# Whole row maxima transposed, pairs post-processed one step earlier, and wider fillers in the late steps

## The chip, the cores and the metric

The kernel runs on all 8 cores of one Trainium2 chip; every core runs the same program on its own share of the tokens. The time is the device time of the slowest core in microseconds (us). The engines are TensorE (PE; its weight loads are listed as PEld), VectorE (DVE), ScalarE (ACT), GpSimd (POOL) and SyncE (SP), which here only issues DMAs. They run side by side and wait for each other on semaphores; each engine works off its own list of instructions in order.

## The reference

For 8 batches of 512 tokens with 128 channels: a layer norm with a modulation computed from `c`, a causal attention with 16 heads in a latent space of 64, a gated residual, a second modulated layer norm, and then a gated recurrence that runs over the *batches* one after the other, again with a gated residual:

```python
mod = (_silu(L0_c) @ L0_wmod).reshape(8, 6, 1, -1)       # sa, ca, ga, sb, cb, gb
h = _layernorm(x) * (1 + ca) + sa
attn = einsum('bhql,bkl->bhqk', q_lat, c_kv) / sqrt(hs)  # causal mask, softmax over k
x = x + ga * y                                           # ga, gb: sign kept, size at least 0.25
h = _layernorm(x) * (1 + cb) + sb
def step(c, xt):                                         # one step for each batch
    ft = sigmoid(xt @ wf.T + c @ uf.T + bf); it = sigmoid(xt @ wi.T + c @ ui.T + bi)
    gt = tanh(xt @ wc.T + c @ uc.T + bc)
    return ft * c + it * gt, None
c_final, _ = lax.scan(step, c0, h)
x = x + gb * tanh(einsum('tbi,oi->tbo', h, wo) + c_final @ uo.T + bo)
```

## The kernel before

Core number r owns the tokens r, r+8, r+16, ... of every batch: 64 queries for each of 8 batches. It computes keys and values of all 512 tokens of a batch by itself.

The work is a software pipeline over **steps** s = -4 to 7 that is written out by hand, one list for each engine (`step(s)` and `last_step()` for PE, and a loop over `SLOTS` for the others). No scheduler moves anything. In step s the kernel works on several batches at once:

- batch s+4: the normalised tokens are transposed (`turn`), modulated by ACT into `hT`, and multiplied into keys, values and queries. ACT copies the high parts of keys and queries, DVE subtracts to get the low parts (`low_keys`, `low_queries`); keys go through DRAM into `Kst`, and POOL multiplies queries by the head mask into `Qst` (`stack_queries`, line 292, b = s+3).
- batch s+2: the **row maxima**. PE makes eight blocks of scores in `psA` (`row_scores`, called A(0) to A(7)), two buffers in turn; DVE reduces each block to one column of `bm` (`reduce`, line 503). A(i) waits for the reduce of block i-2, and over a step's edge A(1) waits for the reduce of block 7 of the batch before.
- batch s+1: the maxima are negated and split into a high and a low part by two small DVE instructions (`negate`, lines 512 and 514), transposed by PE in the next step (`turn_maxima`, line 812), copied by ACT to `nmT` and moved by one DMA into the two extra rows of `Qst`. The extra rows of `Kst` hold 1.0, so that the product adds the negated maximum.
- batch s: the scores themselves, five blocks in `psB` (`scores(s, 0..4)`), each followed by an exponential on ACT (line 378).
- batch s-1: the weighted sum (`weigh`, 64 small matmuls into `psY`), and a copy of the result by ACT (`copy_y`, line 393).

Two batches form a pair (group); batches 6 and 7 are groups of their own (`GROUPS`). A pair's **post-processing** is: `turn_y` (four transposes, line 865), DVE `invert`, `scale`, `residual`, `norm_stats2` (lines 522 to 555), the inverse square root on POOL (`power2`, line 300), DVE `norm_apply2` (line 563), `turn2` on PE (line 873), ACT `modulate2` (line 401), then on PE `gate_biases`, `gate_inputs` and for each batch `gate_state` (line 903), ACT `gate_act` (line 409) and DVE `update` (lines 570 to 576). `post_of(s)` and `gates_in(s)` say in which step a pair's two halves stand: before, the first half (up to the statistics) of pair k stands in step 2k+3 and the second half (from `norm_apply2` on) in step 2k+4. The gates of a batch need the state of the batch before, so the updates form a chain.

`split_biases` (lines 589 to 606) cuts the biases into three bf16 parts on DVE, one piece at the end of each of the steps 0, 1 and 2. `keep_clock_late` and `keep_clock_early` are matmuls of no use to the result ("fillers"): they multiply the constant tile `share`.

POOL's list in a step is: `stack_queries(s+3)`, then the normalisation of batch s+5, then `power2` of the pair of that step. ACT's and DVE's lists can be read below.

## Time and profile before

| | before |
|---|---|
| time, median of 3 runs | 145.54 us (145.23 to 145.58) |
| time of the profiled execution | 145.92 us |
| its span on the slowest core (core 1) | 143.7 us |
| spans of the eight cores | 141.2 to 143.7 us |
| PE busy | 120.6 us (84% of the span) |
| DVE busy | 89.8 us (63%) |
| ACT busy | 56.1 us (39%) |
| POOL busy | 47.8 us (33%) |
| chain that ended last | PE 58%, DVE 25%, issue 5%, ACT 5%, DMA 5% |

The profile's line of TensorE's granted clock, in 40 slices of 3.6 us, reads

```profile
PEclk9999999779999999999999998579999999999555
```

(9 is the full 2.4 GHz; the other level is 1.2 GHz, and a slice can hold both). It is low in three places: near 37 us, near 90 us, and in the last 10 us. "Busy" counts overlapping instructions once, so that the sum of the durations of single rows can be larger than the time between them; where a stretch matters, the time from the start of one instruction to the start of the next is the safer number. The time is 2.2 us longer than the span.

### The profile page before, as it was taken

How to read it: one execution, taken by the hardware profiler on the slowest of the kernel's cores; microseconds unless marked ns; L12 is line 12 of the kernel's file. 1: busy time of each engine (PE TensorE's matmuls, PEld its weight loads, DVE VectorE, ACT ScalarE, POOL GpSimd, SP SyncE). 2: the span in 40 equal slices, each digit the busy share in tenths (PEclk: the TensorE clock that was granted, in tenths of full speed). 3: DMA queues.
4: the chain of work that ended last, by engine and by line, in shares of the span. 5: the costliest groups of instructions: out<-in, count | busy, mean ns of one | idle time of the engine just before them, and what ended most of it. 6: DMA issues, size and time to landing. Idle time of an engine off the chain costs nothing.

```text
span 143.7 us, 3271 instructions; the slowest of 8 cores (141.2 to 143.7 us)
## 1 busy us (share of the span) xinstructions
PE 120.6 (84%) x1210; PEld 95.1 (66%) x1210; DVE 89.8 (63%) x360; ACT 56.1 (39%) x120; POOL 47.8 (33%) x45
## 2 busy tenths in 40 slices
PE   7589896799697998989989965899996999995880
PEld 2156593777465685876876962798884889684750
DVE  6647439329797989959968759635876014665023
ACT  2101235153241665464465551235445465421111
POOL 8491643945829176364372005000001000111000
PEclk9999999779999999999999998579999999999555
DMA  3993058846796764538138308000000000000002
GB/s 101 215 318 116 2 178 222 281 137 140 218 213 188 175 193 153 115 146 193 33 146 215 143 14 219 3 5 0 2 7 0 7 0 7 0 0 0 5 0 73
DMA packets 8032, 15.03 MB, mean 105 GB/s; under 512 B 784, under 2 KB 1488, under 8 KB 8016
## 3 DMA queue, kind: packets, MB, share of 16 engines
q1 hardware_dynamic: 7440, 13.27, 32.5%
q10 hardware_dynamic: 576, 1.55, 4.3%
q8 instruction: 10, 0.16, 0.5%
q14 instruction: 6, 0.05, 0.1%
HBM read 10.30 MB, written 4.46 MB: 103 GB/s over the span
## 4 chain that ended last, share of the span: by engine, by line
PE 58%; DVE 25%; issue 5%; ACT 5%; DMA 5%; SPq 0%; DVEq 0%
PE psM L755 17%; PE psB L755 12%; PE psY L755 9%; PE psA L755 7%; DVE psA L503 7%; DMA W<-w 5%; PE psG L755 3%; PE psG L903 3%; DVE nmp L512 2%; DVE Qn L494 2%; PE psB L903 2%; DVE xn L612 2%; ACT Qn L360 2%; DVE bm L503 1%; PE psM L765 1%
## 5 line engine op out<-in xcount | busy, mean ns | idle before, releaser
L503 DVE CUSTOM_DVE_ANT_0 psA<-psA,causal_a 128x256 f32<-128x256 f32 x64 | 35.5, 569 | 12.8 <-PE psA L755 12.5
L378 ACT ACTIVATE P<-psB 128x512 f32<-128x512 f32 x40 | 23.8, 597 | 23.1 <-PE psB L755 22.9
L755 PE MATMUL psA<-Kst,Qst 96*128 96x256 f32 x64 | 25.4, 427 | 6.8 <-DVE bm L503 6.6
L755 PE MATMUL psB<-Qst,Kst 98*128 98x256 f32 (+3 forms) x128 | 24.2, 303 | 0.0
L755 PEld LDWEIGHTS psB<-Qst,Kst 98*128 98x128 f32 x128 | 18.5, 197 | 2.4 <-issue 1.2
L755 PEld LDWEIGHTS psA<-Kst,Qst 96*128 96x128 f32 x64 | 12.4, 197 | 10.4 <-DVE bm L503 9.7
L300 POOL TENSOR_TENSOR rstd<-varp,expo 128x1 f32<-128x1 f32 (+1 forms) x5 | 2.7, 544 | 49.6 <-DVE varp L555 49.6
L270 POOL TENSOR_TENSOR rstd<-varp,expo 128x4 f32<-128x4 f32 x8 | 8.1, 1012 | 27.3 <-DVE varp L484 27.3
L292 POOL TENSOR_TENSOR Qst<-Qn,W 96x1024 fp32r<-96x1024 f32 x8 | 15.1, 1890 | 4.4 <-PE psB L755 2.3
L755 PE MATMUL psY<-share 96*128 96x256 bf16 (+1 forms) x38 | 11.7, 383 | 1.0 <-POOL share L265 1.0
L755 PE MATMUL psY<-P,Va 128*32 128x32 f32 (+3 forms) x512 | 12.4, 248 | 0.0
L755 PE MATMUL psM<-share 96*128 96x192 bf16 (+1 forms) x48 | 12.1, 262 | 0.0
L755 PEld LDWEIGHTS psY<-P,Va 128*32 128x32 f32 x512 | 10.5, 117 | 1.7 <-issue 0.8
L755 PE MATMUL psB<-causal_b,ident_b 128*128 128x128 bf16 (+2 forms) x48 | 10.7, 250 | 0.0
L338 ACT ACTIVATE hT<-psM,modc 128x512 f32<-128x512 f32 x8 | 6.2, 777 | 11.5 <-PE psM L765 11.5
L755 PE MATMUL psM<-hT,WK 128*128 128x512 f32 x16 | 9.7, 693 | 1.1 <-ACT hT L338 1.1
L570 DVE SCALAR_TENSOR_TENSOR uu<-G,state 128x64 f32<-128x64 f32 x8 | 1.8, 224 | 14.2 <-ACT G L409 14.2
L755 PE MATMUL psM<-hT,WQ 128*96 128x64 f32 x64 | 9.4, 305 | 1.4 <-DVE Kn L488 1.4
L755 PEld LDWEIGHTS psM<-WV,hT 128*128 128x128 f32 x64 | 9.3, 209 | 1.8 <-issue 1.5
L494 DVE TENSOR_TENSOR Qn<-psM,Qn 32x256 fp32r<-32x256 f32 x8 | 3.4, 422 | 10.0 <-ACT Qn L360 10.0
L755 PEld LDWEIGHTS psM<-hT,WQ 128*96 128x96 f32 x64 | 8.1, 191 | 2.1 <-DVE Kn L488 2.1
L755 PE MATMUL psM<-WV,hT 128*128 128x128 f32 x64 | 9.3, 293 | 0.0
(125 smaller groups left out, 200.8 us busy)
## 6 DMA issues: line engine op xcount, KB each, us to landing
Kst<-scratch SPq DMA_DIRECT2D x24, 256.0 KB, 4.2
scratch<-Kn SPq DMA_DIRECT2D x8, 512.0 KB, 3.6
X<-xk SPq DMA_DIRECT2D x8, 256.0 KB, 4.5
W<-w ACTq DMA_DIRECT2D x1, 768.0 KB, 10.4
W<-w ACTq DMA_DIRECT2D x1, 384.0 KB, 6.1
XO<-xo SPq DMA_DIRECT2D x1, 256.0 KB, 4.7
out<-XO SPq DMA_DIRECT2D x2, 128.0 KB, 1.8
W<-w ACTq DMA_DIRECT2D x1, 199.0 KB, 4.7
```

Source lines behind the costliest of these rows:

```text
L270: pool.tensor_tensor(rstd[:, b % 2], varp[:, b % 2], expo[:, :], ALU.pow).then_inc(S["rstd1"], 1)
L292: pool.tensor_tensor(Qst[b % KBUF][0:STACK].rearrange("p g (j h q) -> p (g j) h q", j=NT, h=HG), q.unsqueeze(2).to_broadcast([STACK, n, HG ...
L300: pool.tensor_tensor(rstd2[p], varp2[p], expo[p, 0:1], ALU.pow).then_inc(S["rstd2_done"], 1)
L338: act.activation(hT[:, b % 2], psM[:, 0], ACT.Identity, bias=modc[:, 0, b:b + 1], scale=modc[:, 1, b:b + 1]).then_inc(S["h_done"], 1)
L360: act.activation(Qn[:, b % 2], psM[0:STACK, 1, 0:NG * TQ], ACT.Copy).then_inc(S["q_high"], 1)
L378: act.activation(P[b % 2][:, i], psB[:, (B_ITEMS * b + i) % 2], ACT.Exp, scale=SCALE)\
L494: dve.tensor_tensor(Qn[r, b % 2], psM[r, 1, 0:NG * TQ], Qn[r, b % 2].bitcast(f32), ALU.subtract)\
L503: dve.tensor_tensor_reduce(o, o, causal_a[:, 512 - n:512], 1.0, LOWEST, ALU.add, ALU.max, bm[:, b % 2, i:i + 1]).then_inc(S["a_reduced"], 1)
L512: dve.tensor_scalar(nmp[:, j, 0:A_ITEMS], bm[:, j], -1.0, None, ALU.mult).then_inc(S["nm_done"], 1)
L612: last = dve.tensor_scalar(xn[:, 0, t], X[:, 0, t], mv[:, 0, t, 0:1], rstd[:, 0, t:t + 1], ALU.subtract, ALU.mult)
L755: return pe.matmul(o, l, r, start=start, stop=stop)
L903: last = pe.matmul(gates_of(b)[:, j], w(name), state[:, :], start=False, stop=stop and j == 2, skip_group_check=second)
```

## The change

1. *Maxima.* The two `negate` instructions on DVE and the tile `nmp` are gone. PE transposes `bm` as it is (8 columns in place of 16), as soon as the eighth reduce is done. ACT copies the 8 x 128 result to `mxh` (the high part), and one new DVE instruction, `low_maxima`, subtracts it from PSUM into `mxl`. It stands between `stats1` and the third reduce of the step. SP issues two DMAs of one row each in place of one of two rows, and the second waits for `low_maxima`. The extra rows of `Kst` hold -1.0.
2. *Post-processing.* `post_of` and `gates_in` put every pair one step earlier: the first half in step 2k+2 (with the pair's last `weigh`) and the second half in step 2k+3. ACT's `copy_y` moves ahead of the third exponential. The last step is rewritten on PE, ACT and DVE. The gates of batch 6 move from `psB` to `psA`.
3. *Fillers.* `share` has 128 rows in place of 96. In steps 4 to 6 each of the 13 fillers has 384 columns in place of 192. In the last step there are 3 of 256 columns, four of 512 ahead of the last gates and four of 512 ahead of `turn2(4)`.

```diff
         def post_of(s):
-            return (s - 3) // 2 if s >= 3 and s % 2 else None
-        def gates_in(s):
-            return (s - 4) // 2 if s >= 4 and s % 2 == 0 else None
+            return (s - 2) // 2 if s >= 2 and s % 2 == 0 else None
+        def gates_in(s):
+            return (s - 3) // 2 if s >= 3 and s % 2 else None
...
-                act.activation(nmT[:, b % 2], psM[0:2 * A_ITEMS, 0, 0:128], ACT.Copy).then_inc(S["nm_copied"], 1)
+                act.activation(mxh[:, b % 2], psM[0:A_ITEMS, 0, 0:128], ACT.Copy).then_inc(S["mx_high"], 1)
...
+                if has(s - 1):
+                    copy_y(s - 1)
                 if gk is not None:
                     modulate2(gk)
...
-            def negate(b):
...
+            def low_maxima(b):
+                dve.wait_ge(S["mx_high"], b + 1)
+                dve.tensor_tensor(mxl[:, b % 2], psM[0:A_ITEMS, 0, 0:128], mxh[:, b % 2].bitcast(f32), ALU.subtract)\
+                    .then_inc(S["mx_low"], 1)
...
                 if has(s + 5):
                     stats1(s + 5)
+                if has(s + 1):
+                    low_maxima(s + 1)
                 maxima(2, 3)
...
                 maxima(7, 8)
-                if has(s + 2):
-                    negate(s + 2)
...
-            update(3)
-            invert(2)
-            scale(2)
-            residual(2)
-            norm_stats2(2)
             norm_apply2(2)
             invert(3)
             scale(3)
             residual(3)
             norm_stats2(3)
+            update(4)
             norm_apply2(3)
+            update(5)
             invert(4)
             scale(4)
-            update(4)
             residual(4)
             norm_stats2(4)
-            update(5)
+            update(6)
             norm_apply2(4)
-            update(6)
             update(7)
...
-                pe.wait_ge(S["nm_done"], 2 * b + 2)
+                pe.wait_ge(S["a_reduced"], A_ITEMS * (b + 1))
...
-                        keep_clock_late(192)
+                        keep_clock_late(384)
```

**Where instructions stand.** DVE at the edge between steps 2 and 3, before: the last reduce of batch 4 (line 503), the two negations, the third piece of the biases (lines 603 and 606), and the first reduce of the next step.

```order
L494 TENSOR_TENSOR Qn<-psM,Qn 32x256
L503 ISA psA,bm<-psA,causal_a 128x512
L503 ISA bm 128x1
L503 ISA psA,bm<-psA,causal_a 128x256
L503 ISA bm 128x1
L503 ISA psA,bm<-psA,causal_a 128x512
L503 ISA bm 128x1
L512 TENSOR_SCALAR nmp<-bm 128x8
L514 SCALAR_TENSOR_TENSOR nmp<-bm,nmp 128x8
L603 TENSOR_TENSOR bias_rest<-bias_rest,bias_parts 32x512
L606 CAST bias_parts<-bias_rest 32x512
L503 ISA psA,bm<-psA,causal_a 128x256
```

Now (the reduce is line 506, the biases are lines 600 and 603):

```order
L495 TENSOR_TENSOR Qn<-psM,Qn 32x256
L519 RECIPROCAL rden<-psG 128x16
L532 TENSOR_TENSOR y<-psG,rden 128x8x8 x2
L506 ISA psA,bm<-psA,causal_a 128x512
L506 ISA bm 128x1
...
L548 BN_STATS stat2<-XO 128x6
L550 BN_AGGR mv2<-stat2 128x2
L552 TENSOR_SCALAR varp2<-mv2 128x1
L506 ISA psA,bm<-psA,causal_a 128x512
L506 ISA bm 128x1
L600 TENSOR_TENSOR bias_rest<-bias_rest,bias_parts 32x512
L603 CAST bias_parts<-bias_rest 32x512
L506 ISA psA,bm<-psA,causal_a 128x256
```

The first half of pair 0 has come into this place, the negations are gone, and the bias piece follows at once on the last reduce.

POOL, the end of its list, before: the last two instructions that stack queries (line 292) have the first `power2` (line 300) between them.

```order
L292 TENSOR_TENSOR Qst<-Qn,W 96x1024
L300 TENSOR_TENSOR rstd<-varp,expo 128x1
L292 TENSOR_TENSOR Qst<-Qn,W 96x1024
L300 TENSOR_TENSOR rstd<-varp,expo 128x1 x2
L300 TENSOR_TENSOR rstd<-varp,expo 64x1 x2
```

Now:

```order
L302 TENSOR_TENSOR rstd<-varp,expo 128x1
L294 TENSOR_TENSOR Qst<-Qn,W 96x1024 x2
L302 TENSOR_TENSOR rstd<-varp,expo 128x1 x2
L302 TENSOR_TENSOR rstd<-varp,expo 64x1 x2
```

The first `power2` now stands ahead of the stacking of batch 6, and nothing stands between the stackings of batches 6 and 7.

PE in the last step, before, from the transposes of batch 6's result (the first row) to the last gates:

```order
L865 MATMUL psA<-W,Y 128x128 x4
L755 MATMUL psM<-share 128x256
L903 MATMUL psG<-state,W 128x64 x3
L755 MATMUL psM<-share 128x256
L873 MATMUL psA<-W,xn2 128x64
...
L903 MATMUL psB<-state,W 128x64 x3
L903 MATMUL psB<-state,W 128x64 x3
L873 MATMUL psA<-W,xn2 128x64
L755 MATMUL psB<-h2T,W 128x64 x3
```

Now, from the transposes of batch 7's result on:

```order
L856 MATMUL psA<-W,Y 128x128 x4
L894 MATMUL psA<-state,W 128x64 x3
L747 MATMUL psM<-share 128x512 x4
L747 MATMUL psB<-share,bias_parts 128x64 x3
L747 MATMUL psM<-bias_parts,share 128x256
L747 MATMUL psM<-W,h2T 128x128
L894 MATMUL psB<-state,W 128x64 x3
L747 MATMUL psB<-share 128x512 x4
L864 MATMUL psA<-W,xn2 128x64
L747 MATMUL psB<-h2T,W 128x64 x3
```

One chain of gates (batch 6) stands between the last transposes and the last pair of gates where three stood, and eight wide fillers have come in.

## Rows read from the trace of the kernel before

**Rows 1.** Stretches: length, busy PE, PEld, DVE, ACT, POOL, granted clock, DMA share, GB/s
```profile
75.80:86.50 10.70, 9.44 (x121) 7.66 (x120) 7.58 (x25) 5.77 (x12) 0.70 (x1) 1.00 0.45 132
86.50:99.70 13.20, 11.25 (x126) 9.31 (x126) 7.78 (x25) 4.13 (x10) 2.41 (x2) 0.74 0.22 54
99.70:107.80 8.10, 8.02 (x120) 6.80 (x120) 6.26 (x28) 3.85 (x9) 0.00 (x0) 1.00 0.01 4
107.80:116.10 8.30, 6.82 (x117) 6.06 (x117) 2.53 (x13) 4.18 (x10) 0.55 (x1) 1.00 0.01 3
116.10:141.50 25.40, 20.60 (x248) 16.69 (x245) 11.25 (x47) 7.97 (x19) 1.61 (x3) 0.83 0.01 2
```

**Rows 2.** Timeline at the edge of steps 3 and 4: start, length, engine, instruction, [idle before]
```profile
87.65 0.56 POOL L300 TENSOR_TENSOR rstd<-varp,expo 128x1 f32<-128x1 f32 x1 [11.15 <-DVE varp L555]
88.17 1.89 POOL L292 TENSOR_TENSOR Qst<-Qn,W 96x1024 fp32r<-96x1024 f32 x1
88.27 1.82 DVE L512 TENSOR_SCALAR nmp<-bm 128x8 fp32r<-128x8 f32 x1
90.34 0.09 PEld L812 LDWEIGHTS psM<-W,nmp 128*16 128x16 f32 x1 [1.77 <-DVE nmp L514]
```

**Rows 3.** Line 512 over the whole run, min/median/max ns
```profile
L512 DVE TENSOR_SCALAR nmp<-bm x8: 171/172/1819, 38.6 to 109.5; 128x8 fp32r<-128x8 f32 x8
```

**Rows 4.** Chain that ended last, steps 4 and 5: start, us, what
```profile
91.92 2.29 PE psY L755 x64
102.74 1.25 PE psY L755 x64
```

**Rows 5.** Timeline, PE at two other idles ahead of reduces
```profile
37.00 0.76 PE L755 MATMUL psA<-Kst,Qst 96*128 96x512 f32 x1 [1.04 <-DVE bm L503]
109.90 0.28 PE L812 MATMUL psM<-W,nmp 128*16 128x128 f32 x1 [1.35 <-DVE nmp L514]
```

**Rows 6.** Timeline at the edge of steps 2 and 3
```profile
76.85 0.68 DVE L603 TENSOR_TENSOR bias_rest<-bias_rest,bias_parts 32x512 f32<-32x512 f32 x1
77.56 0.42 DVE L606 CAST bias_parts<-bias_rest 32x512 bf16<-32x512 f32 x1
78.60 0.38 PE L755 MATMUL psA<-Kst,Qst 96*128 96x256 f32 x1
```

**Rows 7.** Timeline at 20 us, a DVE and a POOL instruction at the same time
```profile
20.33 1.89 POOL L292 TENSOR_TENSOR Qst<-Qn,W 96x1024 fp32r<-96x1024 f32 x1 [2.10 <-DVE Qn L494]
21.39 0.87 DVE L620 TENSOR_SCALAR gsign<-gcol 128x16 f32<-128x16 f32 x1
```

**Rows 8.** Timeline in step 3: the first half of a pair
```profile
84.76 0.26 DVE L522 RECIPROCAL rden<-psG 128x16 f32<-128x16 f32 x1
85.33 0.69 DVE L503 CUSTOM_DVE_ANT_0 psA<-psA,causal_a 128x512 f32<-128x512 f32 x1
```

**Rows 9.** Chain that ended last: a pair's matmuls on PE
```profile
82.09 0.44 PE psG L865 x4
111.94 0.27 PE psG L873
112.99 1.06 PE psG L755 x9
114.63 0.64 PE psG L903 x6
```

**Rows 10.** Timeline, fillers of 192 and of 256 columns
```profile
114.39 0.25 PE L755 MATMUL psM<-share 96*128 96x192 bf16 x1
118.85 0.28 PE L755 MATMUL psM<-share 96*128 96x256 bf16 x1
```

**Rows 11.** Timeline in the last step: normalisation of a pair on DVE
```profile
120.63 0.26 DVE L522 RECIPROCAL rden<-psG 128x16 f32<-128x16 f32 x1 [1.16 <-PE psG L865]
123.46 0.35 DVE L563 TENSOR_SCALAR xn<-XO,mv,rstd 128x128 f32<-128x128 f32 x1 [0.66 <-POOL rstd L300]
```

**Rows 12.** Chain that ended last, the end of the kernel
```profile
131.08 0.90 PE psB L903 x6
135.37 1.56 PE psB L755 x6
138.05 1.24 PE psM L755 x2
141.04 0.42 DVE XO L750
```

More of the change, by code:

```diff
@@ L238, in maxima_in @@
             def maxima_in(b):
-                sp.wait_ge(S["nm_copied"], b + 1)
-                if b >= KBUF:
-                    sp.wait_ge(S["b_ready"], B_ITEMS * (b - KBUF + 1))
-                dst = Qst[b % KBUF][STACK:STACK + MAX_ROWS].bitcast(f32)
-                sp.dma_start(dst.rearrange("p g c -> p (g c)"), nmT[:, b % 2]).then_inc(m_in[b % 2], 16)
+                for i, (part, done) in enumerate(((mxh, "mx_high"), (mxl, "mx_low"))):
+                    sp.wait_ge(S[done], b + 1)
+                    if i == 0 and b >= KBUF:
+                        sp.wait_ge(S["b_ready"], B_ITEMS * (b - KBUF + 1))
+                    dst = Qst[b % KBUF][STACK + i:STACK + i + 1].bitcast(f32)
+                    sp.dma_start(dst.rearrange("p g c -> p (g c)"), part[:, b % 2].bitcast(f32))\
+                        .then_inc(m_in[b % 2], 16)
             for s in SLOTS:
@@ L318, in _ @@
                     power2(post_of(s))
-            for g in range(2, 5):
+            for g in range(3, 5):
                 power2(g)
@@ L435, in _ @@
                     high_queries(s + 4)
-                if has(s - 1):
-                    copy_y(s - 1)
                 if gk is not None:
@@ L448, in _ @@
             exp(B - 1, 1)
-            gate_act(3)
+            modulate2(2)
+            copy_y(B - 2)
             exp(B - 1, 2)
-            copy_y(B - 2)
+            gate_act(4)
             exp(B - 1, 3)
             exp(B - 1, 4)
-            modulate2(2)
-            copy_y(B - 1)
-            gate_act(4)
             modulate2(3)
             gate_act(5)
+            copy_y(B - 1)
             gate_act(6)
@@ L501, in reduce @@
                 dve.wait_ge(S["a_ready"], A_ITEMS * b + i + 1)
+                if i == 0 and b > 1:
+                    dve.wait_ge(S["mx_turned"], b - 1)
                 o = psA[:, i % 2, 0:n]
@@ L923, in keep_clock @@
                 mm(bank[:, 0:columns], share[:, :],
[L924 removed]
+                   share[:, 0:64].unsqueeze(1).to_broadcast([128, columns // 64, 64]))
             def keep_clock_early(columns):
@@ L1042, in last_step @@
                 scores(b, 0)
-                weigh(b - 1, 0, range(UNITS))
-                keep_clock_late(256)
+                turn2(2)
                 scores(b, 1)
-                finish_gates(3)
-                weigh(b - 1, 1, range(UNITS))
-                keep_clock_late(256)
+                for kb in range(NT):
+                    end = weigh(b - 1, kb, range(UNITS))
+                end.then_inc(S["pv_done"], 1)
+                gate_biases(2)
+                gate_inputs(2)
                 scores(b, 2)
-                weigh(b - 1, 2, range(UNITS))
-                weigh(b - 1, 3, range(UNITS)).then_inc(S["pv_done"], 1)
-                turn_y(2)
+                finish_gates(4)
+                turn_y(3)
                 keep_clock_late(256)
@@ L1056, in last_step @@
                 output_inputs(1)
+                scores(b, 4)
                 keep_clock_late(256)
-                scores(b, 4)
+                finish_gates(5)
+                turn2(3)
                 weigh(b, 0, range(UNITS))
-                turn_y(3)
                 weigh(b, 1, range(UNITS))
-                keep_clock_late(256)
-                turn2(2)
                 weigh(b, 2, range(UNITS))
                 weigh(b, 3, range(UNITS)).then_inc(S["pv_done"], 1)
-                gate_biases(2)
-                gate_inputs(2)
-                keep_clock_late(256)
-                turn_y(4)
-                keep_clock_late(256)
-                finish_gates(4)
-                keep_clock_late(256)
-                turn2(3)
                 gate_biases(3)
@@ L1076, in last_step @@
                 keep_clock_late(256)
-                finish_gates(5)
+                turn_y(4)
+                finish_gates(6)
+                for _ in range(4):
+                    keep_clock_late(512)
                 gate_biases(4)
                 output_inputs(2)
-                finish_gates(6)
                 gate_state(7, False)
+                for _ in range(4):
+                    keep_clock(psB[:, 1], 512)
                 turn2(4)
```

43 lines of the change are left out of this document (16 added, 27 removed).

## The prediction

> **What bounds the kernel now.** I read the spans of the cores first: five cores stand at 143.5 to 143.7 us and three 1.7 to 2.5 us lower, at about the same clock, so the program and not one core sets the time. Then the chain of waits: it is mostly PE, with DVE at each step's edge. Then I cut the span at the first scores of each step [rows 1]. PE is busy nearly all of step 5 (8.02 of 8.10 us), so that step is bound by PE's own work. Step 4 is the odd one: 13.20 us, at a mean clock of 0.74. The last stretch, 25.40 us, has 0.83.
>
> Step 4 is explained by the timeline at its edge [rows 2]. POOL's `power2` was released by the pair's variance at 87.65, so stacking the queries of batch 7 began only at 88.17; the negation that DVE issued at 88.27 took 1.82 us, and ended as POOL did. Its median is 172 ns [rows 3]: it lost 1.65 us to POOL. The same is to be seen at 21.39, where a `tensor_scalar` on 16 columns took 0.87 us and ended with POOL's instruction of 20.33 [rows 7]. During this PE sat 1.77 us idle, its clock went to the 1.2 GHz level, and the 64 weighing matmuls took 2.29 us where step 5 has 1.25 [rows 4]. With the two score groups and transposes around them this comes to 1.75 us (1.04 for the weighing, an estimate of 0.7 for eight other pieces of 0.06 to 0.14 each).
>
> **The maxima.** Two DVE instructions go, 0.17 us each [rows 3] and about 0.38 a batch with the gap for the semaphore between them, on DVE's path at the edges of steps -1 to 3. `low_maxima` comes: not in the trace; from above it is 0.42 us (a subtraction from PSUM on 256 columns), from below 0.17 (the negation); I take 0.28 as for 128 columns. It stands where PE has the weighing to cover it from step 1 on (1.25 us, [rows 4]). In steps -1 and 0 it costs what the negation gave. Gain until step 2: 0.1 us, with bounds of 0.5 gained and 0.3 lost; at the edges of steps 1 and 2 another 0.3. The second one-row DMA has until the next step's scores, more than 5 us; SP's next issue waits for `low_keys`, over 1 us later on DVE: nothing, at most 0.3 us.
>
> **Step 2 gets the first half of pair 0.** Four transposes, 0.44 us [rows 9], ahead of the queries, which are on the path; `invert` and `scale`, 0.57 us from 84.76 to 85.33 [rows 8], ahead of the sixth reduce, which A(7) waits for. Less the 0.3 to 0.4 above, A(7) comes about 0.55 later.
>
> **The edge of steps 2 and 3 gets what [rows 2] show.** `power2` of pair 0 is now ahead of stacking batch 6 on POOL, as it was ahead of batch 7. The statistics end about 2.2 us after the sixth reduce's start; POOL's 0.56 follow, then its 1.89, beginning within 0.1 us of the end of DVE's last reduce. In the place of the negation stands the third bias piece, a subtraction of 0.68 and a cast of 0.42 [rows 6]. A cast of 512 columns that takes 0.42 where the subtraction of 512 takes 0.68 runs in DVE's fast mode; I treat it like the negation. If only the cast is blocked it is lost 1.1 us, if the subtraction is too, 1.8; nearest is the row where all of POOL's instruction was waited for, so 1.8. In sum A(2) of step 3, at 78.60 before [rows 6], comes 2.8 later: 0.55, 0.45 for residual and statistics between the reduces beyond what the negations gave, and 1.8.
>
> The Trainium skill, "SBUF — State Buffer", section "Who interferes with whom", has a DVE instruction with two SBUF inputs contend with a GpSimd instruction that reads SBUF, beside copies, casts and `tensor_scalar`. [Rows 2, 7] agree for `tensor_scalar`; no row has the other form beside a busy POOL. By it the bias subtraction would wait as well.
>
> PE then idles some 1 us before A(1) and 2 us before A(2). The clock fell around idles of 1.04 and 1.77 us and stayed up at one of 1.35 [rows 2, 5]. I expect it to fall here, and take 1.7 us, the price in step 4; bounds 0 and, if it stays low twice as long, 3.4.
>
> **Step 3** also gets the second half: 0.27 and 1.06 us of PE's work ahead of the queries, less 0.44 of `turn_y`, so 0.9 [rows 9]. The gates of batch 0 (0.64) fall between A(5) and A(7), where PE waited for DVE; without the 0.57 of [rows 8] A(7) comes 0.45 nearer to the queries. Step 4 thus begins 2.8 + 0.9 - 0.45 + 1.7 = 4.95 later.
>
> **Step 4** loses the stall, 1.65, and the low clock, 1.75; the wait of its A(1) for a reduce that stood behind post-processing, 0.7; and the second half, 0.27 + 1.06 + 0.64. It gets a first half's transposes and a gate, 0.44 + 0.64, and the fillers. A filler of 256 columns takes 0.03 us more than one of 192 [rows 10], so 192 more cost 0.08, and 13 of them 1.04; the step is bound by PE, so all of it counts. Sum -3.95: step 5 begins 1.0 later. The updates' three DVE instructions stand at its edge beside POOL's stacking of batch 7; that may cost 0.5.
>
> **Step 5** is bound by PE [rows 1]: +1.97 - 0.44 - 0.64 for the exchange, +1.04 for fillers, +0.4 for A(1), which now waits behind the post-processing of step 4: +2.3. **Step 6**: -1.97 + 0.64 + 0.44, +1.04, and the 1.35 us that PE waited for the negated maxima [rows 5] shrink to 0.15: -1.1. Step 7 begins 2.2 to 2.3 later.
>
> **The last step** took 25.35 us from its first scores to the last addition (116.1 to 141.46, [rows 1, 12]). Now: `turn2(2)` can go 3.3 us after the transposes of step 6 (120.63 to 123.81 in [rows 11], and a semaphore at either end), of which 2.1 are covered by step 6, so at 1.2. Scores, weighing, an exponential and `modulate2` on ACT, gates and inputs 1.06, scores, a gate: the transposes of batch 6 stand at 5.45. DVE's normalisation up to the variance takes 2.2 and an update 0.62, so the next gate starts at 9.0; then it (0.64), `turn2`, 1.25 of weighing and 0.9 of inputs: transposes of batch 7 at 12.1. Again 2.4 and 0.62, so the gate of batch 7 starts at 15.55, takes 0.65, four fillers 0.86 (an estimate of 0.21 for each, from the 0.03 per 64 columns), and `turn2(4)` is at 17.05: the statistics would allow 16.0. To the end it takes 5.55 at the full clock: the two pieces of 1.56 and 1.24 [rows 12] shrink to about 0.9 and 0.65, as the same six matmuls of a gate take 0.90. Total 22.6, so -2.75. If the clock falls in the end all the same, 1.3 of it goes; the first lower part is near the fillers, so I leave it at full.
>
> **Sum.** +2.25 - 2.75, and rounding: -0.45 us. The profiled execution would give 145.92 - 0.45 = 145.47; it lies 0.38 above the median of the runs, so my figure for the median is 145.54 - 0.45 = 145.1. A change of 0.3% is 0.44 us, about the least that can be told from none here.
>
> **Rivals.**
> - *The stall moves, the clock holds.* Step 3 has keys, values and queries on PE beside the wait, and the 1.35 us idle of [rows 5] did no harm. Against it: the idle is longer and has another before it. -0.45 - 1.7 = -2.15: 143.4. Chance 0.2.
> - *There is no new stall*: the split is through, or the cast isn't blocked, as DVE's last reduce and POOL's start lie within 0.1 us [rows 2]. Then clock and stall are both spared, -0.45 - 1.8 - 1.7 = -3.95: 141.6. Chance 0.08.
> - *Slower: the low clock of step 3 lasts over its whole PE part.* In step 4 only some 4 us of work lay under the low level; step 3 has 10 us of PE's work after A(2), and no fillers (these start in step 4) to raise it. If over 5 us of it run at half, the price passes 2.2 us and the gain is gone; at twice the price, 3.4, it is -0.45 + 1.7 = +1.25, and with the end's clock down too more. 146.8. Chance 0.22. Against it: PE is busy throughout once A(2) is out.
> - *The rule on two SBUF inputs holds for the updates too*, at the edge of steps 3 and 4, where POOL's stacking of batch 7 (1.89 us) now starts beside the last reduce: `update(0)` waits up to 1.0 us, a gate and A(2) behind it 0.5 to 1.0. By the page named above this would be so. +0.3: 145.8. Chance 0.15.
>
> **Chances.** My forecast has 0.35, of it 0.16 below 145.1, 0.1 within, 0.09 above 145.98; the rivals as given, the fourth with 0.03, 0.07 and 0.05. So faster 0.47, same 0.17, slower 0.36. The likeliest case alone spans 144.0 to 146.3 (bounds of the maxima and of the blocked bias piece). With 2 in 10 left out, the range is 142.6 to 147.3.
>
> **What would show it.** DVE's bias cast or subtraction at the edge of steps 2 and 3 with over 1.4 us in place of 0.42 or 0.68; the clock below 1 in step 3 and at 1 in step 4; the weighing in step 3 at over 2 us, in step 4 at 1.25; the negation's stall gone; steps 4, 5 and 6 at about 9.3, 10.4 and 7.2 us; the last gates at full clock and `turn2(4)` behind fillers. I am wrong where step 3 is under 12 us, or where step 5 is not longer than before.

## The result, and the profile after

The changed kernel takes **143.37 us** (median of 4 runs, 142.75 to 143.76) where the kernel before took 145.56 beside it (145.23 to 145.65): ratio 0.985, 95% interval 0.981 to 0.9889, so 2.2 us or 1.5% faster. The forecast was 145.1 with a range of 142.6 to 147.3: the sign and the range hold, the size is off by 1.7 us. The number came out at the first rival, "the stall moves, the clock holds" (143.4), though the clock did not hold on six of the eight cores, as the rows below show. The profiled execution took 143.76 us, 2.16 less than that of before. In some executions the cores of one die run at a lower clock than the others; the ratios leave these out, but two profiles below were taken in such an execution (without the eight fillers of 512 columns, and the changed kernel once more), so lengths from these two support a point only beside another run's.

To read the clock from a row: the 64 weighing matmuls of a batch take 1.32 us at the full level and 2.36 at the half one (1.25 and 2.29 when counted to the next instruction, as in [rows 4]), and the two matmuls of the keys take 1.02 to 1.10 or 1.92.

The page of the changed kernel, its slowest core:

```profile
span 141.9 us, 3275 instructions; the slowest of 8 cores (137.6 to 141.9 us)
PE 120.1 (85%) x1212; PEld 93.6 (66%) x1212; DVE 89.8 (63%) x352; ACT 56.7 (40%) x120; POOL 48.0 (34%) x45
PEclk9955599999869997799999689999999999999855
PE 55%; DVE 23%; DMA 12%; issue 4%; ACT 3%; SPq 1%; POOL 0%; DVEq 0%
```

The same stretches as in [rows 1], from the first scores of steps 3, 4, 5, 6 and 7 (length, busy PE, PEld, DVE, ACT, POOL, granted clock, DMA share, GB/s):

```profile
77.50:90.30 12.80, 11.94 (x134) 9.47 (x131) 9.45 (x27) 6.47 (x15) 2.63 (x3) 0.87 0.36 101
90.30:99.20 8.90, 8.72 (x121) 7.19 (x120) 7.12 (x27) 3.92 (x9) 1.67 (x1) 1.00 0.38 92
99.20:108.70 9.50, 9.09 (x126) 7.64 (x126) 5.63 (x23) 4.39 (x11) 0.55 (x1) 1.00 0.02 3
108.70:115.60 6.90, 6.86 (x111) 5.89 (x111) 3.41 (x15) 3.75 (x8) 0.00 (x0) 1.00 0.01 4
115.60:141.10 25.50, 18.70 (x240) 15.21 (x237) 9.11 (x38) 7.63 (x18) 1.74 (x3) 0.85 0.04 12
```

(The last stretch ends at 139.69, when the last addition is done; it is 24.1 us long on this core.) Step 4 has lost its stall and its low clock, 8.9 us in place of 13.2 [rows 1]; step 3 has become the odd one, 12.8 for 10.7; step 5 is longer, 9.5 for 8.1, step 6 shorter.

The timeline of the same core at the edge of steps 2 and 3 answers [rows 2] and [rows 6]:

```profile
78.31 0.56 POOL L302 TENSOR_TENSOR rstd<-varp,expo 128x1 f32<-128x1 f32 x1 [3.85 <-DVE varp L552]
78.83 1.89 POOL L294 TENSOR_TENSOR Qst<-Qn,W 96x1024 fp32r<-96x1024 f32 x1
78.92 2.35 DVE L600 TENSOR_TENSOR bias_rest<-bias_rest,bias_parts 32x512 f32<-32x512 f32 x1
79.75 1.92 PE L747 MATMUL psM<-hT,WK 128*128 128x512 f32 x2
81.30 0.42 DVE L603 CAST bias_parts<-bias_rest 32x512 bf16<-32x512 f32 x1
82.34 0.39 PE L747 MATMUL psA<-Kst,Qst 96*128 96x256 f32 x1
```

The stall is where the prediction put it. The bias subtraction took 2.35 us for 0.68, 1.67 lost to POOL's stacking, and the cast behind it stayed at 0.42: of "the cast" and "the subtraction", it was the subtraction that was blocked. The cast began only at 81.30, after POOL's instruction had ended at 80.72, so no row shows what a cast beside it would do. **The Trainium skill**, "SBUF — State Buffer", section "Who interferes with whom", has a DVE instruction with two SBUF inputs contend with a GpSimd instruction that reads SBUF; the trace agrees (2.35 us beside 1.89). What the prediction had not seen is in the fourth row: the keys of batch 7 run on PE *beside* the wait, at half speed (1.92 us; 1.10 before).

What the low clock costs beside the wait can be read from the same execution. Six cores had keys of 1.91 or 1.92 us there, but cores 0 and 4 kept the full clock. Core 0:

```profile
76.67 2.34 DVE L600 TENSOR_TENSOR bias_rest<-bias_rest,bias_parts 32x512 f32<-32x512 f32 x1
77.14 1.02 PE L747 MATMUL psM<-hT,WK 128*128 128x512 f32 x2
80.09 0.38 PE L747 MATMUL psA<-Kst,Qst 96*128 96x256 f32 x1 [1.62 <-DVE bm L506]
```

With the full clock PE stands idle for 1.62 us until A(2); with the half clock it works through that time. On all eight cores A(2) begins 4.85 or 4.86 us after the first scores of the step, so beside this stall the low clock cost nothing.

For the accounting I use a mark that stands in every core: the start of the first exponential of each batch on ACT, and the first `tanh` of the output (line 465; "tail" below is from batch 7's first exponential to it). Lengths in us, typical core; the tail had two or three lengths, by core:

| from batch ... to the next | 0 | 1 | 2 | 3 | 4 | 5 | 6 | tail |
|---|---|---|---|---|---|---|---|---|
| before | 9.00 | 9.80 | 10.41 | 10.34 | 13.2 | 8.11 | 8.40 | 22.48 |
| changed | 9.33 | 9.80 | 11.04 | 12.48 | 8.88 | 9.57 | 6.95 | 20.05 on five cores, 21.2 to 21.65 on three |

Ahead of batch 0 there is one more difference: from `hT` of batch 3 to that of batch 4 it is 8.01 us before and 8.51 after. Core 6, the slowest, is not typical: this interval took 9.44 us and batches 0 and 1 took 9.83 and 10.42, at a granted clock of 0.88 from 36 to 50 us and 0.83 from 50 to 60. So it is the slowest by its first part as well as by its last.

In the end of the kernel, two cores of one execution. The slowest, core 6:

```profile
133.61 1.54 PE L747 MATMUL psB<-h2T,W 128*128 128x64 f32 x6 [0.49 <-ACT h2T L403]
136.29 2.07 PE L747 MATMUL psM<-W,state 128*128 128x256 f32 x4 [0.61 <-DVE state L577]
```

and core 2, which had the full clock there:

```profile
133.98 0.88 PE L747 MATMUL psB<-h2T,W 128*128 128x64 f32 x6 [0.49 <-ACT h2T L403]
136.00 1.13 PE L747 MATMUL psM<-W,state 128*128 128x256 f32 x4 [0.87 <-DVE state L577]
```

The pieces of 1.56 and 1.24 in [rows 12] are 0.90 and 0.71 in the chain of core 2, near the forecast 0.9 and 0.65. Seven cores have the full clock there; core 6 has not. On cores 0 and 4, whose tails are 21.6 us, the low clock lay earlier, in the second weighing of the last step (2.31 us on core 0).

### The profile page after: what moved, and what is told of

Its sections match the earlier page's. It is cut to its first block, busy times and chain, and to the rows that moved or that the text cites. A ratio compares the mean times of both kernels' runs of the same rounds, so it can differ in the third digit from the quotient of the medians.

```text
span 141.9 us, 3275 instructions; the slowest of 8 cores (137.6 to 141.9 us)
## 1 busy us (share of the span) xinstructions
PE 120.1 (85%) x1212; PEld 93.6 (66%) x1212; DVE 89.8 (63%) x352; ACT 56.7 (40%) x120; POOL 48.0 (34%) x45
## 4 chain that ended last, share of the span: by engine, by line
PE 55%; DVE 23%; DMA 12%; issue 4%; ACT 3%; SPq 1%; POOL 0%; DVEq 0%
PE psM L747 17%; PE psA L747 10%; PE psB L747 9%; PE psY L747 8%; DVE psA L506 5%; DMA Kst<-scratch 5%; DMA W<-w 4%; PE psG L894 3%; DMA scratch<-Kn 3%; PE psG L747 2%; DVE xn L609 2%; DVE bias_rest L600 2%; PE psM L757 2%; DVE Qn L495 1%; ACT Qn L362 1%
## 5 line engine op out<-in xcount | busy, mean ns | idle before, releaser
L506 DVE CUSTOM_DVE_ANT_0 psA<-psA,causal_a 128x256 f32<-128x256 f32 x64 | 35.5, 565 | 12.2 <-PE psA L747 11.6
L747 PE MATMUL psA<-Kst,Qst 96*128 96x256 f32 x64 | 27.2, 453 | 6.3 <-DVE bm L506 5.7
L380 ACT ACTIVATE P<-psB 128x512 f32<-128x512 f32 x40 | 23.8, 597 | 20.6 <-PE psB L747 20.6
L747 PE MATMUL psB<-Qst,Kst 98*128 98x256 f32 (+3 forms) x128 | 25.3, 311 | 0.0
L747 PEld LDWEIGHTS psB<-Qst,Kst 98*128 98x128 f32 x128 | 19.4, 197 | 3.1 <-issue 2.5
L294 POOL TENSOR_TENSOR Qst<-Qn,W 96x1024 fp32r<-96x1024 f32 x8 | 15.1, 1892 | 15.4 <-PE psB L747 12.5
L747 PEld LDWEIGHTS psA<-Kst,Qst 96*128 96x128 f32 x64 | 12.8, 206 | 10.5 <-DVE bm L506 8.7
L747 PE MATMUL psM<-share 128*128 128x384 bf16 (+2 forms) x46 | 13.9, 330 | 0.0
L747 PE MATMUL psM<-hT,WK 128*128 128x512 f32 x16 | 11.7, 825 | 1.1 <-ACT hT L340 1.1
L747 PE MATMUL psY<-share 128*128 128x256 bf16 (+1 forms) x38 | 11.5, 372 | 1.0 <-POOL share L267 1.0
L340 ACT ACTIVATE hT<-psM,modc 128x512 f32<-128x512 f32 x8 | 6.2, 777 | 12.4 <-PE psM L757 12.4
L747 PE MATMUL psY<-P,Va 128*32 128x32 f32 (+3 forms) x512 | 10.6, 235 | 0.0
L747 PEld LDWEIGHTS psY<-P,Va 128*32 128x32 f32 x512 | 9.7, 110 | 1.1 <-issue 0.6
L506 DVE DVE_READ_ACCUMULATOR2_ANT bm<- 128x1 f32 x64 | 8.4, 132 | 0.2
## 6 DMA issues: line engine op xcount, KB each, us to landing
W<-w ACTq DMA_DIRECT2D x1, 768.0 KB, 10.3
```

Source lines behind the costliest of these rows:

```text
L294: pool.tensor_tensor(Qst[b % KBUF][0:STACK].rearrange("p g (j h q) -> p (g j) h q", j=NT, h=HG), q.unsqueeze(2).to_broadcast([STACK, n, HG ...
L340: act.activation(hT[:, b % 2], psM[:, 0], ACT.Identity, bias=modc[:, 0, b:b + 1], scale=modc[:, 1, b:b + 1]).then_inc(S["h_done"], 1)
L380: act.activation(P[b % 2][:, i], psB[:, (B_ITEMS * b + i) % 2], ACT.Exp, scale=SCALE)\
L506: dve.tensor_tensor_reduce(o, o, causal_a[:, 512 - n:512], 1.0, LOWEST, ALU.add, ALU.max, bm[:, b % 2, i:i + 1]).then_inc(S["a_reduced"], 1)
L747: return pe.matmul(o, l, r, start=start, stop=stop)
```

## The experiments

Twelve kernels ran, in four groups, each with its own runs of the kernel before; between these, the kernel before took 146.73, 146.08, 147.18 and 146.96 us, so kernels of different groups are compared by their ratio to it, and by the lengths above. The groups ran on three chips, and a ratio need not remove all of a chip's share.

### Which part brings the gain

**The maxima alone**, in the kernel before: turned whole, split by `mxh` and `mxl`, rows of -1; pairs and fillers as before.

```diff
-                if has(s + 2):
-                    negate(s + 2)
...
+                if has(s + 1):
+                    low_maxima(s + 1)
```

> Kernel before with only the maxima handled the new way (no negations, low_maxima after stats1, two one-row DMAs). Theory A, the stall of the negation beside POOL was what step 4 lost: 1.65 us of stall and about 1.75 us of low clock go, and values() waits for low_maxima in steps -1 and 0 for 0.8 us in sum, so -2.6 us, ratio 0.982, and step 4 is near 10 us with the clock at 1.0. Theory B, the edge of steps 3 and 4 loses its clock through the idle ahead of A(7) and A(1) anyhow: only 1.65 us of stall go, less 0.8, so -0.9 us, ratio 0.994. If the gain of the whole change is in the moved pairs alone: +0.8 us.

Measured: 144.96 us, ratio 0.9826 (0.9733 to 0.9919). Core 3 at the edge where the kernel before had its stall [rows 2]:

```profile
88.26 0.69 DVE L507 CUSTOM_DVE_ANT_0 psA<-psA,causal_a 128x512 f32<-128x512 f32 x1
88.95 1.89 POOL L294 TENSOR_TENSOR Qst<-Qn,W 96x1024 fp32r<-96x1024 f32 x1
89.60 0.70 DVE L507 CUSTOM_DVE_ANT_0 psA<-psA,causal_a 128x512 f32<-128x512 f32 x1 [0.20 <-PE psA L753]
90.21 0.71 DVE L561 TENSOR_SCALAR xn<-XO,mv,rstd 128x128 f32<-128x128 f32 x1
90.87 2.27 PE L753 MATMUL psY<-P,Va 128*32 128x128 f32 x64
```

DVE's reduce, which reads PSUM, takes 0.70 beside POOL's instruction, as without it; the `tensor_scalar` from SBUF takes 0.71 for 0.35. The stall of 1.65 us is gone, and the length of batch 4 falls from 13.2 to 10.9 on three cores and 11.6 to 12.4 on the others. The clock still falls (the weighing takes 2.27 us, where the full clock gives 1.32), so theory A's ratio came, but not its full clock in step 4. So the maxima alone bring as much as the whole change, within the intervals.

**The change without the maxima**: pairs and fillers as changed, the two negations back.

```diff
-                if has(s + 1):
-                    low_maxima(s + 1)
...
+                if has(s + 2):
+                    negate(s + 2)
```

> Changed kernel with the old negations put back (pairs one step earlier and fillers as changed). The negation of batch 4 then meets POOL's stacking at the edge of steps 2 and 3 and takes about 1.8 us there in place of the bias subtraction, so that edge costs 0.4 us more; the one of batch 5 meets the stacking of batch 7 at the next edge, up to 1.0 us in place of update(0)'s 0.8; no wait of values() for low_maxima, 0.8 us less. Sum near 0 against the changed kernel: 143.2 to 143.8 us. If the maxima carry most of the gain: 145 us or more.

Measured: 145.84 us, ratio 0.9927 (0.9888 to 0.9965), the second of the two expectations and not the sum near 0. Core 0, edge of steps 2 and 3:

```profile
75.78 1.89 POOL L292 TENSOR_TENSOR Qst<-Qn,W 96x1024 fp32r<-96x1024 f32 x1
75.88 1.82 DVE L511 TENSOR_SCALAR nmp<-bm 128x8 fp32r<-128x8 f32 x1
77.93 0.68 DVE L602 TENSOR_TENSOR bias_rest<-bias_rest,bias_parts 32x512 f32<-32x512 f32 x1
78.13 1.97 PE L749 MATMUL psM<-hT,WK 128*128 128x512 f32 x2
80.42 0.56 PE L749 MATMUL psA<-Kst,Qst 96*128 96x256 f32 x1
```

Here the negation catches the stall and the subtraction is spared, the same rule with another victim. But PE's `turn_maxima` needs the negated maxima and the keys stand behind it, so the slow keys begin only *after* the wait. In the changed kernel they run beside it. Batch 3's length is 14.4 to 14.9 here and 12.5 with the new maxima: that is 2.1 us. The weighing of step 3 is slow here on all eight cores (2.13 to 2.36 us), and the tail is 20.05 on all eight. By the ratios, 0.9927 here and 0.979 to 0.985 with them, the new maxima bring about 1% on top of pairs and fillers.

### What the fillers cost and give

**192 columns** in steps 4 to 6 instead of 384 (128 rows and the wide ones in the last step kept):

```diff
-                        keep_clock_late(384)
+                        keep_clock_late(192)
```

> Changed kernel with the 39 fillers of steps 4 to 6 at 192 columns again (128 rows kept). Theory A, fillers are paid for by a busy PE and the clock holds without them: 13 x 0.08 = 1.04 us a step in steps 4 and 5, a little less in 6, so -2.5 to -3.1 us against the changed kernel, 140.3 to 140.9 us. Theory B, the wide fillers hold the clock: it falls in one of steps 4 to 6 for 3 to 7 us and the time is 143.4 us or more.

Measured: 143.69 us, ratio 0.9804 (0.971 to 0.9897), no difference to the changed kernel that can be told. The time is that of theory B, but the clock fell in the last step, not in steps 4 to 6. The lengths show why: batches 4 to 6 take 8.43, 9.22 and 6.40, which is 0.45 + 0.35 + 0.55 = 1.35 us less, and the tail is 21.7 on six cores and 21.9 and 22.8 on two, against 20.05 or 21.2. In the last step of core 0:

```profile
114.76 0.34 PE L864 MATMUL psG<-W,xn 128*128 128x128 f32 x1 [1.40 <-DVE xn L560]
115.59 2.36 PE L747 MATMUL psY<-P,Va 128*32 128x128 f32 x64
```

What the narrow fillers save, the clock takes back in the first weighing of the last step (2.36 for 1.32).

**Without the eight fillers of 512 columns** in the last step:

```diff
-                for _ in range(4):
-                    keep_clock_late(512)
...
-                for _ in range(4):
-                    keep_clock(psB[:, 1], 512)
```

> Changed kernel without the eight fillers of 512 columns in the last step. turn2(4) comes up to 0.86 us earlier. If the fillers hold the clock: it falls ahead of the last gates, these and the last products take 0.6 and 0.65 us longer each, so +0.4 us (143.8). If they don't matter to it: -0.8 us (142.6).

Measured: 144.07 us, ratio 0.9852 (0.977 to 0.9933). Its tails are 19.7 to 20.9 us, about 0.3 shorter at the best (19.7 for 20.05), less than the 0.86 for four of them in the forecast. The wide ones show no gain of their own, and neither expectation is told from the other.

**96 rows instead of 128**, columns as changed:

```diff
-                   share[:, 0:64].unsqueeze(1).to_broadcast([128, columns // 64, 64]))
+                   share[:, 0:64].unsqueeze(1).to_broadcast([BIAS_PARTS * 32, columns // 64, 64]))
```

> The changed kernel with fillers of 96 rows instead of 128, columns as changed. Theory: a matmul streams its columns whatever its rows, and the granted clock goes by when PE is busy, so nothing changes: ratio 0.98, step 3 of 12.5 or 13.6 us, last stretch of 20.05 or 21.2 us. Rival: more rows hold the clock up; with 96 the last stretch is 21.2 us or more on all cores, and the time 0.5 to 1 us longer.

Measured: 146.54 us, ratio **0.9999** (0.9958 to 1.0041): against the kernel before on its own chip, none of the gain is left. The fillers take the same time (four of 512 columns 1.03 us in both). The order of instructions is the same. On core 2, the slowest, the last step begins so:

```profile
118.44 0.30 PE L864 MATMUL psG<-W,xn 128*128 128x128 f32 x1 [1.07 <-DVE xn L560]
118.98 2.22 PE L747 MATMUL psY<-P,Va 128*32 128x128 f32 x64
136.25 1.54 PE L747 MATMUL psB<-h2T,W 128*128 128x64 f32 x6 [0.49 <-ACT h2T L403]
138.93 2.07 PE L747 MATMUL psM<-W,state 128*128 128x256 f32 x4 [0.61 <-DVE state L577]
```

This core is low twice in its tail (22.72 us). The other seven had this weighing at 1.32 behind the same idle of 1.07, as all cores of the changed kernel did behind their 1.07 to 1.09. Every execution of this kernel has at least one core of 143.9 to 145.3 us at a mean clock of 0.923 or 0.924; in the nine executions behind the changed kernel's ratios no core is over 142.0. Five cores had the weighing of step 3 at 2.32 to 2.36 us too, and batch 3 at 13.7 to 13.8, where the changed kernel's first profile had 12.5 on all. My theory ("a matmul streams its columns whatever its rows, nothing changes") fell, if the chip did not do it: the changed kernel itself never ran on this chip. A chip that spoils every variant is ruled out by the last kernel below, 0.9731 with 128 rows in the same group.

**The old fillers throughout**, with new maxima and pairs (96 rows, 192 columns, no wide ones):

> The changed kernel with its maxima and its pairs, but with fillers as before: 96 rows, 192 columns in steps 4 to 6, none of 512 columns in the last step. Theory: the fillers' longer form costs 1.35 us in steps 4 to 6 and the clock gives as much back in the last step, so the time is that of the changed kernel (ratio 0.98), with steps 4 to 6 of 8.4, 9.2 and 6.4 us and a last stretch of 21.4 to 21.8 us on all cores instead of 20.05 to 21.2. Rival: without rows and columns the clock falls in steps 4 to 6 as well, where PE waits for DVE, and the time is 1 us or more above the changed kernel's (ratio 0.987 or more).

Measured: 145.97 us, ratio 0.9939 (0.9902 to 0.9977). My theory fell here too: tails were not 21.4 to 21.8 on all cores but 22.8 to 24.5 on six of them. Core 2 is at half speed in the first weighing and from the second one to the end (granted clock 0.50 from 128 us on):

```profile
115.99 2.36 PE L747 MATMUL psY<-P,Va 128*32 128x128 f32 x64
124.63 1.86 PE L747 MATMUL psY<-P,Va 128*32 128x128 f32 x64
132.07 1.54 PE L894 MATMUL psB<-state,W 128*128 128x64 f32 x6 [0.94 <-DVE state L573]
137.09 2.08 PE L747 MATMUL psM<-W,state 128*128 128x256 f32 x4 [0.60 <-DVE state L577]
```

From the kernels in this part: maxima alone 0.983; pairs added with the old fillers 0.994, so the pairs alone may cost about 1% (1.6 us), though the two intervals overlap; new fillers added 0.979 to 0.985. Against the kernel with 192 columns and 128 rows (0.9804) the old fillers lack only the rows and the wide ones, and the wide ones did nothing by themselves. That points to the rows again, but the two kernels ran on different chips and their intervals all but touch (0.9897 and 0.9902), so it is argued, not shown.

**The same test of the rows in another kernel**, the fastest one found (below):

> The kernel with both moves, whose ratio to the kernel before was 0.9675, with fillers of 96 rows instead of 128 and the same columns. Theory (from the run with 96 rows, whose fillers take the same time): more rows hold the clock up; with 96, one core or more in most executions runs the first weighing of the last step at 2.2 to 2.4 us where all cores had 1.32, or has another low stretch, and the slowest core is 1.5 to 2.5 us later: ratio 0.978 to 0.985. Rival: rows do nothing, and the ratio of 1.00 in that run came from its chip, whose kernel before also took 147.18 us: ratio 0.965 to 0.972, all weighings of the last step at 1.32 us.

Measured: 142.70 us, ratio 0.9715 (0.9658 to 0.9772), against 0.9675 (0.9625 to 0.9726) with 128 rows. It lies between the two expectations, and the intervals overlap. No core had the slow weighing of the last step (1.32 on all); tails were 20.6 to 21.2 on all eight, where 128 rows gave 20.06 on three and 21.1 to 21.2 on five. The 2 us or more of the first test are not repeated; a small loss or none fits. That rows matter is likely in the changed kernel and not shown in this one; how much is open. The test that is missing is both forms side by side on one chip.

### What the stall and the wait of the values are worth

The changed kernel once more, as a measure on the same chip for the next three:

> The changed kernel unchanged, as the measure for the three others on the same chip, since the kernel before took 145.56 us on the first chip and 146.73 on the second. Both theories: 1.2 to 1.8% under the kernel before, as on the first chip (ratio 0.985); step 3 (first exponential of batch 3 to that of batch 4) 12.5 us, step 4 8.9, step 5 9.6, step 6 7.0.

Measured: 143.18 us, ratio 0.979 (0.9741 to 0.9839). Lengths as in the table, but batch 3 took 12.5 on four cores and 13.5 or more on four. Leaving out core 2 (15.33), a core that paid in step 3 (13.5 to 13.7) had a tail of 20.05, and one that did not (12.5) had 21.2 or 21.6: the sum is 33.5 to 34.1 on all of them. The kernel with the bias piece moved (below) shows the same: four cores with 13.4 to 13.6 and 20.05, four with 12.1 to 12.2 and 21.2.

**`low_maxima` ahead of `stats1`.** A miss of the prediction's first term is behind this. In the changed kernel, core 6:

```profile
50.06 0.27 DVE L512 TENSOR_TENSOR mxl<-psM,mxh 8x128 fp32r<-8x128 f32 x1
50.48 1.13 PE L747 MATMUL psM<-WV,hT 128*128 128x128 f32 x8 [0.73 <-DVE mxl L512]
```

`low_maxima` reads PSUM, so `values` may overwrite that bank only behind it; and on DVE it stands behind `stats1`, 1.4 us of work on this core (48.67 to 50.06). In steps -1 and 0 PE has nothing else to do.

```diff
-                if has(s + 5):
-                    stats1(s + 5)
                 if has(s + 1):
                     low_maxima(s + 1)
+                if has(s + 5):
+                    stats1(s + 5)
```

> The changed kernel with low_maxima ahead of stats1 on DVE. Theory: in steps -1 and 0 the values' matmul waits for low_maxima, which stands behind stats1; that made the interval from hT(3) to hT(4) 8.51 us instead of 8.01 and from hT(4) to hT(5) 9.34 instead of 9.01. Ahead of stats1 both go back, to 8.0 and 9.0: 0.8 us less in all, about 142.6 where the unchanged one has 143.4. Rival: the high part comes from ACT later than stats1 could have begun, so DVE now waits at low_maxima, stats1 and the state it feeds come later, and the time is the same or up to 0.5 us more.

Measured: 143.35 us, ratio 0.9787 (0.9727 to 0.9846): no gain. Yet the wait is gone, `hT` of batch 3 to 4 takes 8.10 on five cores and batch 0's length is 8.77 on six, 0.4 and 0.56 less. Core 0 of it, steps 2 and 3:

```profile
75.53 1.87 PE L747 MATMUL psM<-hT,WK 128*128 128x512 f32 x2
78.49 0.58 PE L747 MATMUL psA<-Kst,Qst 96*128 96x256 f32 x1 [0.53 <-DVE bm L506]
79.00 2.37 PE L747 MATMUL psY<-P,Va 128*32 128x128 f32 x64
```

Three cores of eight had a length of 14.2 there (12.5 usual) and 20.5 in the tail: where the low clock reaches into the weighing, 1.7 is lost and the 0.96 gained is gone. On other cores it fell at new places (batch 0 took 9.98 us on two, batches 1 and 2 took 10.3 and 11.3 on two). On core 2, which has none of these, no length grew and the 0.96 is kept, so it is not the rival's late `stats1` that took the gain.

**The third bias piece behind `low_maxima` of step 3**, away from the edge:

```diff
-                if 0 <= s < 3:
+                if 0 <= s < 2:
                     split_biases(s)
...
+                if s == 3:
+                    split_biases(2)
```

> The changed kernel with the third bias piece (a subtraction and a cast of 512 columns) moved from the edge of steps 2 and 3 to step 3, behind low_maxima. Theory (the piece is what waits for GpSimd's stacking of the queries of batch 6): the 2.35 us subtraction and 0.42 us cast leave the path between the last reduce and A(2); step 3 goes from 12.5 to 10.5 us or less, the clock stays up on all cores, and the time falls by 1.5 to 2 us, unless the clock then falls in the last step, as it did with the smaller fillers (1.7 us given back). Rival: the statistics of the pair or the next reduce run into the same wait instead; then step 3 stays above 12 us and the time moves by under 0.5 us.

Measured: 143.26 us, ratio 0.9789 (0.9729 to 0.9849): no gain either. Core 1:

```profile
76.07 1.89 POOL L294 TENSOR_TENSOR Qst<-Qn,W 96x1024 fp32r<-96x1024 f32 x1
76.98 1.92 PE L749 MATMUL psM<-hT,WK 128*128 128x512 f32 x2
77.91 1.42 PE L749 MATMUL psB<-Qst,Kst 98*128 98x256 f32 x2
78.27 0.68 DVE L600 TENSOR_TENSOR bias_rest<-bias_rest,bias_parts 32x512 f32<-32x512 f32 x1
79.22 0.42 PE L749 MATMUL psA<-Kst,Qst 96*128 96x256 f32 x1
```

The cause named is right (the subtraction takes 0.68 again), the expected time is wrong, and so is the rival: no other instruction ran into the wait. What stood behind the stall was PE itself. A(2) comes 4.50 us after the step's first scores instead of 4.86, because the keys and scores ahead of it run at half clock; of the 1.5 to 2 us, 0.36 are left. And on four cores the low clock goes on into the weighing: 13.4 to 13.6.

**Both moves:**

> Both of the two moves in one. Theory: 0.8 and 1.5 to 2 us add up, so 2.3 to 2.8 us under the unchanged one, about 141. Rival: the clock takes back 1 to 1.7 us in the last step or in step 3 once more of PE's idle time is gone, so no more than 1.3 us less.

Measured: **141.42 us** (140.9 to 142.4), ratio **0.9675** (0.9625 to 0.9726), 1.8 us under the changed kernel and 4.7 under the kernel before, on the same chip. The parts' gains are 0.96 us (steps -1 and 0) and 0.36 (step 3): here they arrive. The gain of 1.8 lies between the two expectations, above the rival's 1.3 and under the theory's 2.3. The weighing of step 3 takes 1.32 on five cores and 1.46 to 1.74 on three, where either move alone had 2.36 on three or four. This is the fastest version found. Why the clock spares it is not settled.

**Four more fillers at the edge of steps 2 and 3**, on top of both moves:

```diff
+                    if (s == 2 and i >= 6) or (s == 3 and 1 <= i <= 2):
+                        pe.wait_ge(S["y_copied"], 2)
+                        keep_clock_early(256)
```

> The kernel with both moves, and four more fillers of 256 columns into the free half of psY: ahead of A(6) and A(7) of step 2 and of A(1) and A(2) of step 3, where PE waits for DVE's reduces. Theory: with the stall gone, step 3 stays at 12.2 us since the clock falls behind PE's idle of 1.15 and 0.73 us at its edge (keys 1.91 us for two matmuls instead of 1.02, queries 1.42 instead of 1.1 or less, in some cores the weighing 1.5 to 2.4 instead of 1.32). With fillers in the idle time the keys take 1.0 to 1.1 us on all cores and step 3 goes to 10.6 to 11.2 us: about 1 us less than with both moves alone (ratio to the kernel before 0.960 or less, where that had 0.9675). Rival: the low clock comes about once in a core whatever stands there, and only moves: then step 3 is shorter but the last step (20.05 or 21.2 us) is 21.2 or more on all cores, or step 4 or 5 gets it, and the ratio stays at 0.965 to 0.970.

Measured: 142.77 us, ratio 0.9731 (0.9673 to 0.979); not better, perhaps worse. On core 0 it does what it should:

```profile
74.97 0.50 PE L749 MATMUL psA<-Kst,Qst 96*128 96x512 f32 x1 [0.91 <-DVE bm L506]
76.24 0.28 PE L749 MATMUL psY<-share 128*128 128x256 bf16 x1
77.13 0.50 PE L749 MATMUL psA<-Kst,Qst 96*128 96x512 f32 x1 [0.61 <-DVE bm L506]
77.59 1.02 PE L749 MATMUL psM<-hT,WK 128*128 128x512 f32 x2
```

The keys take 1.02, and batch 3's length is 10.70. So 12.2 to 10.7 is what the clock costs in that step. But only three cores of eight got it; the other five had 1.90 to 1.92 and 12.3, with tails of 20.05 to 21.2 as before. The slowest core sets the time, so three cores gain nothing.

With this run all four cases of the edge are measured, as the time from the first scores of step 3 to A(2) (2.80 us in the kernel before):

| | full clock | half clock at the keys |
|---|---|---|
| with the stall | 4.86 (changed kernel, cores 0 and 4) | 4.86 (changed kernel, the other six) |
| without it | 3.11 (this kernel, three cores) | 4.50 (bias piece moved, all eight) |

Taking away the clock's fall alone gives nothing, taking away the stall alone 0.36 us, and taking away both 1.75.

## Why the prediction was right or wrong

- **Stall gone from step 4, new one at the edge of steps 2 and 3: right**, with its size (1.67 lost, 1.8 taken). A(2) came 4.86 us after the first scores of step 3 for 2.80 before, which is +2.06 where the steps' terms (2.8 less the 0.55 of step 2) said 2.25.
- **"I expect it to fall here, and take 1.7 us": failed, and it is the largest part of the miss.** The clock did fall, on six of eight cores. But on the slowest core the low stretch lay over keys and scores that ran beside DVE's wait; it was over before the weighing (1.32). I added the price to the stall as if they followed each other; they covered each other, and cores 0 and 4, with the full clock, had the same 4.86 us. From A(2) to the first scores of step 4 it took 7.94 us, 7.90 before. The forecast had +0.45 and +1.7. The run with the bias piece moved shows the same from the other side.
- **Rival one, "the clock holds", gives the right number, and its premise held on two cores of eight; on the other six the clock fell and cost nothing**. Rival three, the low clock lasting over step 3's work, happened in part on some cores of later runs (batch 3 at 13.4 to 14.3 us, once 15.3), and rival four's mechanism is in the trace at the next edge, while its 0.3 us on the sum is not to be seen (step 4 took less than forecast):

```profile
90.08 1.89 POOL L294 TENSOR_TENSOR Qst<-Qn,W 96x1024 fp32r<-96x1024 f32 x1 [9.36 <-PE psB L747]
91.05 1.01 DVE L567 SCALAR_TENSOR_TENSOR uu<-G,state 128x64 f32<-128x64 f32 x1
```

  An update's first instruction, 0.21 to 0.23 by its two neighbours, took 1.01 and ended with POOL's.
- **"The maxima, gain until step 2: 0.1 us": failed, in sign.** +0.50 and +0.33 us in steps -1 and 0, against -0.1 and a bound of 0.3 lost. I priced `low_maxima` by its own length (0.28 taken, 0.27 measured) and not by who waits for the bank that it reads. The wait was visible in the order of the code.
- **Step 2**: batch 2's length grew by 0.63; forecast 0.55 for A(7).
- **Fillers, "13 of them 1.04 a step": mis-sized.** 3.1 us forecast over steps 4 to 6, 1.35 measured. "Bound by PE, so all of it counts" was not so: over these three lengths PE was idle for 1.2 us with 192 columns and for 0.6 with 384, so 0.6 us of the wider fillers went into waits. Where the other 1.15 us went is open.
- **Steps 4, 5, 6**: -4.3, +1.5 and -1.45 us, against -3.95, +2.3 and -1.1. All three a little better, by the fillers' term.
- **The last step, 22.6 at full clock**: 24.1 on the slowest core from first scores to last addition, and 1.2 less with the tail of 20.05, so 22.9. The sequence held to 0.3 us; "I leave it at full" held on seven of eight cores for the last gates and failed on the one that sets the time, worth 1.2; two more cores lost 1.6 to a low clock earlier in the step.

In sum, against the forecast: +0.9 from the maxima and +1.5 from the end, -1.7 from the clock in step 3, -1.8 from the fillers, -0.5 from the pair in step 3, together -1.6. From -0.45 this leads to -2.05, and -2.16 was measured on the profiled executions. Errors of both signs cancelled in part. The sum goes by typical lengths, and the two slowest cores differ in more: from the first `hT` to that of batch 3 it took 25.3 us on core 1 before and 23.4 on core 6 after, and from there to the first exponential of batch 2 27.7 against 30.4, of which the maxima explain 0.8. The forecast has no term for either, and that the two cancel to 0.2 us is luck, as is the closeness of -2.05 to -2.16. And a whole term was missing: nothing in the forecast asked what the fillers' 128 rows do.

## What to carry to other kernels

Price a low clock and a stall of another engine together, by asking which of them PE's next needed instruction really waits for: removing either alone may bring next to nothing (0 and 0.36 us here, and 1.75 for both). Price a new instruction by the bank or buffer it holds and by what stands ahead of it in its queue, not by its length. Where the clock falls at another place on each of eight cores, a remedy counts only once it works on all of them.

## What was not expected of the hardware

- Fillers of 128 rows and of 96 rows take the same time (1.03 us for four of 512 columns), and the same kernel with the one takes 0.979 to 0.985 of the time before and with the other 0.9999, though on another chip. In a second kernel the difference was 0.9675 to 0.9715, inside the noise. So it is a lead and not a rule.
- With the same instructions in the same order, cores of one execution differ in where the clock falls: with the bias piece moved, batch 3 and tail together took 33.3 to 33.6 us on all eight, the fall being paid in the one or in the other. It is no law: in the first profile of the changed kernel five cores had 12.5 and 20.05. Their clock fell beside the stall (keys 1.91 or 1.92), where it was free; the two that kept it there (1.02) had tails of 21.6.
- Half the clock came about behind PE idles as short as 1.15 and 0.74 us (edge of steps 2 and 3) on six cores of the changed kernel, and not behind the same idles (1.15 and 0.73) on the other two; likewise 1.07 us ahead of the last step's weighing did no harm on seven cores and did on the eighth.
- A DVE `scalar_tensor_tensor` and `tensor_tensor` from SBUF, with 0.22 and 0.68 us of work of their own, each lasted until POOL's 1.89 us instruction had ended or beyond (1.01 and 2.35); the reduce, which reads its scores from PSUM and a mask from SBUF, did not (0.70, as without it).
